# A fused pass over graph edges: hand-overs moved to later steps, and one of its one-hots compared on VectorE instead of transposed on TensorE

## The chip, the cores and the metric

The kernel runs on one core of a Trainium2 chip. The metric is the device time of one execution in microseconds, as the median of several runs. The engines are TensorE (PE in the profile; PEld is its weight load), VectorE (DVE), ScalarE (ACT), GpSimd (POOL) and SyncE (SP), which issues plain DMAs.

## The reference, cut to what matters

Two graph layers run over 3125 nodes with 256 features and 50,000 edges, which are sorted by destination. The first layer is an attention layer with its own softmax; the change doesn't touch it. The second layer does this for each edge, head by head (4 heads of 64):

```python
mod_k  = K[src] + 0.2 * rel_w[edge_relations]            # 64 relations, one 64-vector for all heads
scores = einsum('ehd,ehd->eh', Q[dst], mod_k) / 64 ** 0.5
seg_max = segment_max(scores, dst)
ex      = exp(scores - seg_max[dst])
denom   = segment_sum(ex, dst)
agg     = segment_sum(ex / denom[dst] * V[src], dst)
out     = layernorm(x + layernorm(where(deg > 0, agg, V) @ Wo + bo + x) * gamma + beta)
```

## The kernel before, in words

The nodes are cut into 25 windows of 128, which is one window for the 128 partitions. The edges are cut into 220 groups of 256 (two tiles of 128) such that all destinations of a group lie in one window. The stages run one after the other: `prepare`, `layer0_edges`, `layer0_sum`, `layer0_nodes`, `layer1_edges` (the fused pass, which the change edits), `layer1_nodes`.

The fused pass is a software pipeline that is written out by hand. Each engine has a function `step(r, b)` that does its part of step 20r + b. `pipeline` (L1007) calls it for 20 steps in straight code, for ten rounds of a hardware loop of 20 steps each, and for the steps that are left. A ring of 20 slots `kv` holds the gathered rows of keys and values, one slot for a group. Semaphore counts order everything; each engine works its own list strictly in order. In step n, with the lines of the profile:

- SP (L1101, L1102) loads for group n the destinations and relation numbers of its 256 edges, repeated over the partitions (`wide`, int16). It waits until the one-hots of group n - 4 are made.
- POOL (L1116) gathers the key and value rows of group n in two indirect DMAs. It waits until the sums of group n - 20, which had the same slot, are done.
- DVE makes the one-hots of group n + 2: `hot_t` (L1254), with window nodes on partitions and edges along the row, and `hot_r` (L1255), with relations on partitions. Then it adds the relation part to the keys (L1260), multiplies by the queries (L1265), does its part of the chain, adds the sums of an old group into the accumulator `acc` (L1279), and reduces the products to scores (L1270).
- PE multiplies `hot_r` with the relation table (`relations`, L1140), transposes `hot_t` into PSUM (L1144), which gives a one-hot with edges on partitions, does the sums of an old group (`sums`, L1152: this transposed one-hot times the scaled values), and fetches the queries of group n + 1 by `hot_t` times the query table (`queries`, L1133).
- ACT scales the values of group n - 15 by their weights (L1203, eight small operations) and copies the transposed one-hot from PSUM into the slot (L1222), over the keys, which are used up by then.

For each batch of ten groups there is a chain that finds the maximum of each segment. It is handed to and fro between PE, DVE and ACT, at positions 0 to 4 of the steps after the batch: `lay_out` (L1284), `in_tiles` (L1293 to L1298), `between_tiles` (L1305 to L1328), `from_other_tiles` (L1334 to L1340), `below_max` (L1344). After these come the weights (ACT, L1227) and `rescale` (L1355, L1356), which scales the sums of a window that goes on from the batch before. In the kernel before, PE does the transposes and small matmuls of a position in the same step in which DVE makes their input.

`add_group` and `queries` need the window number of their group. Each loads it from memory into a register of its engine (`value_load`), once for each group. Layer 0's sum pass already loads two window numbers at a time, packed as 25a + b, for its additions (L791 to L796), and takes them apart with register arithmetic. Three numbers say how many steps behind its load a group is scaled, summed and added: `WEIGH_LAG` 15, `SUM_LAG` 16, `ADD_LAG` 17.

Of the kernel before, what the change touches and what calls it, by code (L numbers as in the profile page):

```python
# [24 lines left out]
ALU = mybir.AluOpType  # L25
ACT = mybir.ActivationFunctionType
# [43 lines left out]
WEIGH_LAG, SUM_LAG, ADD_LAG = BATCH + 5, BATCH + 6, BATCH + 7  # L70
# [953 lines left out]
def layer1_edges(nc, i, t):  # L1024
# [10 lines left out]
    CHAIN = 31  # L1035
    with ExitStack() as ctx:
# [3 lines left out]
        rel_fifth = sb("rel_fifth", [RELS, HD], F32)  # L1040
# [30 lines left out]
        lane_row = sb("lane_row", [1, P], F32)  # L1071
        factor = sb("factor", [P, HEADS], F32)
# [3 lines left out]
        ps_h = psum("ps_h", [P, TPG, P])  # L1076
        ps_c = psum("ps_c", [P, 512])
        s = sems("rel_in rel_made set acc_zero at_set hots query_ready rel_ready with_rel multiplied scored turned hot_kept weighed scaled summed kept "
                 "chain rows_turned keys_kept ends_out carried factored maxed turn")
# [10 lines left out]
        with nc.Block() as block:  # L1090
# [31 lines left out]
            def _(pe):  # L1122
                mm, turn = nc.tensor.matmul, nc.tensor.transpose
                pe.wait_ge(s.rel_made, 1)

                def queries(r, b):
                    g, h = RING * r + b, b % SL
                    win = pe.value_load(t.dst_win[0:1, bass.ds(g, 1)], min_val=0, max_val=NW - 1)
                    query = t.table[:, bass.ds(win, 1), 0:D].rearrange("p a m -> p (a m)")
                    pe.wait_ge(s.hots, g + 1)  # L1130
# [5 lines left out]
                def relations(r, b):  # L1136
                    g, h = RING * r + b, b % SL
                    wait_count(pe, s.with_rel, g - 1)
                    for q in range(TPG):
                        last = mm(ps_r[b % 2][:, q, :], hot_r[:, h, q * P:(q + 1) * P], rel_fifth[:, :], start=True, stop=True)  # L1140
                    last.then_inc(s.rel_ready, 1)
                    wait_count(pe, s.hot_kept, g)
                    for q in range(TPG):
                        last = turn(ps_h[:, q, :], hot_t[:, h, q * P:(q + 1) * P], t.ident[:, :])  # L1144
                    last.then_inc(s.turned, 1)

                def sums(r, b, lag):
                    g, slot = RING * r + b - lag, (b - lag) % RING
                    pe.wait_ge(s.scaled, g + 1)
                    wait_count(pe, s.kept, g - 1)  # L1150
# [4 lines left out]
                def step(r, b):  # L1155
                    if live(r, b, 0):
                        relations(r, b)
                    if live(r, b, SUM_LAG):
                        sums(r, b, SUM_LAG)
                    if live(r, b, -1):  # L1160
                        queries(r if b < RING - 1 else r + 1, (b + 1) % RING)
                    at0 = chain_of(r, b, 0)
                    if at0:
                        k = at0[0]
# [474 lines left out]
```

## Time and profile before

| what | value |
|---|---|
| median of 3 runs | 2311.01 us (2305.14 to 2315.79) |
| the profiled execution | 2308.21 us |
| its span | 2306.5 us, 48115 instructions |
| busy over the span | PE 81%, PEld 57%, DVE 73%, ACT 53%, POOL 50% |
| steady part of the fused pass, 1300 to 2140 us | PE 84%, DVE 83%, ACT 56%, POOL 45% busy |

The profile is one execution. Times in the views are microseconds from the start of its span, unless marked ns. "Busy" is the time with at least one operation of the engine running. Operations of one engine overlap a little, so the time that an operation takes on an engine without idle time is the distance from its start to the next start, and not its own duration. A releaser named "issue" means that the engine's operation waited for nothing that the profile shows. PEclk is the granted clock of TensorE, where 1.00 is 2.4 GHz and 0.50 is 1.2 GHz.

### The profile page before, as it was taken

The numbers are of one execution on the slowest core, as the hardware profiler recorded it, in microseconds if no ns is written. First come the engines' busy times: TensorE is split into PE (matmuls) and PEld (weight loads), VectorE is DVE, ScalarE is ACT, GpSimd is POOL, SyncE is SP. The second block draws the span as 40 slices with busy tenths as digits, with TensorE's granted clock in tenths as the row PEclk, the third lists the DMA queues.
The fourth block names the chain that finished last, engine by engine and source line by source line (L and its number), as shares of the span: only waits on it lengthen the run. The fifth ranks groups of instructions, "written<-read, shape, count | busy, mean of one in ns | idle before, by whom it ended". The sixth has DMA issues, their size and how long they took to land. (4 is left out here: it accounts for less than half of the span.)

```text
span 2306.5 us, 48115 instructions
## 1 busy us (share of the span) xinstructions
PE 1861.3 (81%) x7418; PEld 1315.1 (57%) x7419; DVE 1689.3 (73%) x4853; ACT 1231.4 (53%) x4740; POOL 1157.9 (50%) x1660
## 2 busy tenths in 40 slices
PE   7689887887888709997877888887888888888586
PEld 5467666665665507665435665665665666566343
DVE  1994477777776729999707787888888888888467
ACT  2123587666776709997220455554555555555610
POOL 1000377777777759997006244444444444444072
PEclk8768899888888959999995788888798888888855
DMA  3034366555555419996237355565565555658321
GB/s 99 6 108 154 86 171 166 154 155 153 146 150 147 122 54 269 269 270 186 68 103 215 98 161 143 142 159 144 135 162 143 148 153 143 157 154 128 82 74 44
DMA packets 331370, 324.21 MB, mean 141 GB/s; under 512 B 96936, under 2 KB 290342, under 8 KB 331134
## 3 DMA queue, kind: packets, MB, share of 16 engines
q1 hardware_dynamic: 274942, 154.06, 27.1%
q0 software_dynamic: 56320, 169.13, 24.5%
q14 instruction: 91, 0.75, 0.1%
q8 instruction: 17, 0.28, 0.0%
HBM read 241.72 MB, written 87.98 MB: 143 GB/s over the span
## 5 line engine op out<-in xcount | busy, mean ns | idle before, releaser
L1116 POOL DMA_INDIRECT layer_edges_kv<-keys_and_values,layer_edges_at x440 | 419.4, 953 | 620.0 <-PE layer_edges_ps_s L1152 405.9
L674 POOL DMA_INDIRECT rows_by_src<-layer_edges_row,layer_edges_at x440 | 435.3, 989 | 223.5 <-issue 219.2
L1203 ACT ACTIVATE layer_edges_kv<-layer_edges_kv 128x64 f32<-128x64 f32 x1760 | 440.7, 336 | 1.1
L632 PE MATMUL layer_edges_ps_f<-all_table,layer_edges_hot 128*128 x880 | 282.7, 449 | 49.2 <-ACT layer_edges_row L659 47.9
L1152 PE MATMUL layer_edges_ps_s<-layer_edges_kv 128*128 128x264 f32 x880 | 278.4, 445 | 40.4 <-DVE all_acc L1279 31.0
L1133 PE MATMUL layer_edges_ps_q<-all_table,layer_edges_hot_t 128*128 x880 | 289.0, 460 | 20.8 <-DVE layer_edges_hot_r L1255 20.5
L764 PE MATMUL layer_sum_ps<-layer_sum_rhs,layer_sum_hot 128*128 128x260 f32 x880 | 220.8, 409 | 57.7 <-POOL layer_sum_rhs L732 57.7
L1222 ACT ACTIVATE layer_edges_kv<-layer_edges_ps_h 128x256 f32<-128x256 f32 x220 | 84.1, 382 | 335.7 <-DVE layer_edges_prod L1260 335.2
L625 PE MATMUL layer_edges_ps_a<-all_table,layer_edges_hot 128*128 128x100 f32 x880 | 213.9, 379 | 51.0 <-DVE layer_edges_terms L562 39.6
L1133 PEld LDWEIGHTS layer_edges_ps_q<-all_table,layer_edges_hot_t 128*128 128x128 f32 x880 | 195.3, 232 | 85.3 <-issue 51.2
L632 PEld LDWEIGHTS layer_edges_ps_f<-all_table,layer_edges_hot 128*128 128x128 f32 x880 | 176.8, 219 | 107.6 <-issue 85.3
L625 PEld LDWEIGHTS layer_edges_ps_a<-all_table,layer_edges_hot 128*128 128x128 f32 x880 | 166.2, 223 | 107.9 <-ACT layer_edges_hot L645 40.4
L764 PEld LDWEIGHTS layer_sum_ps<-layer_sum_rhs,layer_sum_hot 128*128 128x128 f32 x880 | 152.1, 191 | 126.4 <-issue 58.1
L1152 PEld LDWEIGHTS layer_edges_ps_s<-layer_edges_kv 128*128 128x128 f32 x880 | 170.9, 216 | 80.1 <-ACT layer_edges_kv L1203 44.4
L749 ACT ACTIVATE layer_sum_rhs<-layer_sum_rin,layer_sum_rhs 128x64 f32<-128x64 f32 x660 | 178.1, 332 | 0.0
L1140 PEld LDWEIGHTS layer_edges_ps_r<-layer_edges_rel_fifth,layer_edges_hot_r 64*128 64x128 f32 x880 | 134.9, 218 | 70.8 <-issue 61.4
L1279 DVE TENSOR_TENSOR all_acc<-all_acc,layer_edges_ps_s 128x264 f32 x220 | 94.4, 429 | 105.2 <-issue 77.6
L1260 DVE TENSOR_TENSOR layer_edges_prod<-layer_edges_kv,layer_edges_ps_r 128x512 f32<-128x512 f32 x220 | 148.4, 675 | 27.8 <-PE layer_edges_ps_r L1140 26.1
L1140 PE MATMUL layer_edges_ps_r<-layer_edges_rel_fifth,layer_edges_hot_r 64*128 64x64 f32 x880 | 167.7, 318 | 0.0
L1265 DVE TENSOR_TENSOR layer_edges_prod<-layer_edges_prod,layer_edges_ps_q 128x512 f32<-128x512 f32 x220 | 151.1, 687 | 7.5
L784 DVE TENSOR_SCALAR layer_sum_hot<-all_cols,layer_sum_rin 128x128 f32<-128x128 f32 x440 | 153.6, 389 | 0.0
L1270 DVE TENSOR_REDUCE layer_edges_score<-layer_edges_prod 128x8 f32<-128x512 f32 x220 | 149.7, 681 | 0.4
(275 smaller groups left out, 3110.0 us busy)
## 6 DMA issues: line engine op xcount, KB each, us to landing
layer_sum_rin<-rows_by_src SPq DMA_DIRECT2D x220, 264.0 KB, 3.2
layer_edges_wide<-edge_rows SPq DMA_DIRECT2D x220, 128.0 KB
layer_edges_wide<-edge_rows SPq DMA_DIRECT2D x220, 64.0 KB
rows_by_src<-prepare_neutral SPq DMA_DIRECT2D x50, 264.0 KB
rows_by_src<-layer_edges_row,layer_edges_at POOLq DMA_INDIRECT x440
layer_edges_kv<-keys_and_values,layer_edges_at POOLq DMA_INDIRECT x440, 3.6
layer_edges_wide<-edge_rows SPq DMA_DIRECT2D x220, 32.0 KB
layer_edges_edge<-edge_records SPq DMA_DIRECT2D x220, 8.0 KB
```

The source lines that it names most:

```text
L625: last = nc.tensor.matmul(ps_a[b % 2][:, q, 0:NW * HEADS], hot[:, b, 0, q * P:(q + 1) * P], t.table[:, :, HD:HEADS * FH:FH], start=True, s ...
L632: last = nc.tensor.matmul(ps_f[b % 2][:, q, 0:HEADS * FH], hot[:, b, 1, q * P:(q + 1) * P], feats, start=True, stop=True)
L674: pool.indirect_dma_start(t.rows_dram, bass.IndirectOffsetOnAxis(ap=at[:, b, q:q + 1], axis=0), row[:, b, q, :], None, bounds_check=NROWS - 1,
L749: last = nc.scalar.activation(rhs[:, b, 0, h * HD:(h + 1) * HD], rin[:, b, 0, h * HD:(h + 1) * HD], ACT.Copy, scale=rhs[:, b, 0, D + h:D + ...
L764: last = nc.tensor.matmul(ps[b % BANKS][:, 0:D + HEADS], hot[:, b, q, :], rhs[:, b, q, :], start=q == 0, stop=q == TPG - 1)
L784: last = nc.vector.tensor_scalar(hot[:, b, q, :], t.cols[:, :], rin[:, b, q, D + HEADS:D + HEADS + 1], None, ALU.is_equal)
L1116: pool.indirect_dma_start(kv[:, b, q, 0:KVROW], None, t.both_dram, bass.IndirectOffsetOnAxis(ap=at[:, b // BATCH, b % BATCH * TPG + q:b % ...
L1133: last = mm(ps_q[b % 2][:, q, :], hot_t[:, h, q * P:(q + 1) * P], query, start=True, stop=True)
L1140: last = mm(ps_r[b % 2][:, q, :], hot_r[:, h, q * P:(q + 1) * P], rel_fifth[:, :], start=True, stop=True)
L1152: last = mm(ps_s[slot % 2][:, 0:SLOTW - D], kv[:, slot, q, 0:P], kv[:, slot, q, D:SLOTW], start=q == 0, stop=q == TPG - 1)
L1203: last = nc.scalar.activation(v, v, ACT.Copy, scale=kv[:, slot, q, WT + h:WT + h + 1])
L1265: tt(prod[:, b % 2, :, :], prod[:, b % 2, :, :], ps_q[b % 2][:, :, :], ALU.mult).then_inc(s.multiplied, 1)
```

## The change

PE no longer transposes `hot_t`. DVE compares the edge's node number in its window, already kept with edges on partitions (`t.local`), with the column numbers, and writes the result straight into the slot; ACT copies nothing any more. The relation table is split into three bf16 parts whose sum is the float32 table, `hot_r` becomes bf16, and `relations` uses three bf16 matmuls for each tile. `queries` fetches for the step's own group and not for the next one. Window numbers are loaded in pairs. PE's part of each chain position comes one step later, after the queries and ahead of the sums, and the sums stand last in a step. DVE's part of the chain stays at its positions, except `rescale`, which goes from position 7 to 8. DVE and not ACT copies the keys of the chain out of PSUM, and ACT makes the weights and the rescaling factor at position 5. Sums and additions are one step later.

```diff
-WEIGH_LAG, SUM_LAG, ADD_LAG = BATCH + 5, BATCH + 6, BATCH + 7
+WEIGH_LAG, SUM_LAG, ADD_LAG = BATCH + 5, BATCH + 7, BATCH + 8
...
-        hot_r = sb("hot_r", [RELS, SL, GE], F32)
+        hot_r = sb("hot_r", [RELS, SL, GE], BF16)
+        rel3 = sb("rel3", [RELS, 3, HD], BF16)
...
                 def queries(r, b):
                     g, h = RING * r + b, b % SL
-                    win = pe.value_load(t.dst_win[0:1, bass.ds(g, 1)], min_val=0, max_val=NW - 1)
+                    if b % 2 == 0:
+                        pair[:] = [pe.value_load(t.dst_pair[0:1, bass.ds(RING // 2 * r + b // 2, 1)], min_val=0, max_val=NW * NW - 1)]
+                    win = pair[0] // NW if b % 2 == 0 else pair[0] % NW
...
                 def relations(r, b):
                     g, h = RING * r + b, b % SL
+                    pe.wait_ge(s.hots, g + 1)
                     wait_count(pe, s.with_rel, g - 1)
                     for q in range(TPG):
-                        last = mm(ps_r[b % 2][:, q, :], hot_r[:, h, q * P:(q + 1) * P], rel_fifth[:, :], start=True, stop=True)
+                        for part in range(3):
+                            last = mm(ps_r[b % 2][:, q, :], hot_r[:, h, q * P:(q + 1) * P], rel3[:, part, :], start=part == 0, stop=part == 2)
                     last.then_inc(s.rel_ready, 1)
-                    wait_count(pe, s.hot_kept, g)
-                    for q in range(TPG):
-                        last = turn(ps_h[:, q, :], hot_t[:, h, q * P:(q + 1) * P], t.ident[:, :])
-                    last.then_inc(s.turned, 1)
...
                 def step(r, b):
                     if live(r, b, 0):
                         relations(r, b)
-                    if live(r, b, SUM_LAG):
-                        sums(r, b, SUM_LAG)
-                    if live(r, b, -1):
-                        queries(r if b < RING - 1 else r + 1, (b + 1) % RING)
-                    at0 = chain_of(r, b, 0)
+                        queries(r, b)
+                    if chain_of(r, b, 1):
...
+                    if live(r, b, SUM_LAG):
+                        sums(r, b, SUM_LAG)
                 pipeline(pe, step)
...
-                    if live(r, b, 0):
-                        act.wait_ge(s.turned, RING * r + b + 1)
-                        act.wait_ge(s.with_rel, RING * r + b + 1)
-                        nc.scalar.activation(kv[:, b, :, 0:P], ps_h[:, :, :], ACT.Copy).then_inc(s.hot_kept, 1)
...
+                def edges_by_node(r, b):
+                    g = RING * r + b
+                    dve.wait_ge(s.with_rel, g + 1)
+                    tt(kv[:, b, :, 0:P], t.cols[:, :].unsqueeze(1).broadcast_to([P, TPG, P]),
+                       t.local[:, bass.ds(g * TPG, TPG)].unsqueeze(2).broadcast_to([P, TPG, P]), ALU.is_equal).then_inc(s.edge_hot, 1)
...
                 def add_group(r, b, lag):
                     g, slot = RING * r + b - lag, (b - lag) % RING
-                    win = dve.value_load(t.dst_win[0:1, bass.ds(g, 1)], min_val=0, max_val=NW - 1)
+                    if b % 2 == 0:
+                        half = RING // 2 * r + (b - lag) // 2
+                        pair[:] = [dve.value_load(t.dst_pair[0:1, bass.ds(half, 1)], min_val=0, max_val=NW * NW - 1)]
+                    win = pair[0] // NW if b % 2 == 0 else pair[0] % NW
...
-                    dve.wait_ge(s.keys_kept, k + 1)
+                    v.tensor_copy(key_row[:, :], ps_c[0:ROWS, P:2 * P]).then_inc(s.chain, 1)
...
-                    dve.wait_ge(s.factored, k + 1)
+                    dve.wait_ge(s.carried, k + 1)
                     v.tensor_copy(back[:, :], ps_c[0:ROWS, 320:322]).then_inc(s.chain, 1)
+                    v.tensor_copy(down_lane[:, :], ps_c[:, 324:324 + HEADS]).then_inc(s.chain, 1)
...
                     if live(r, b, 0):
+                        edges_by_node(r, b)
                         reduce(r, b)
```

## Rows read from the trace of the kernel before

**Rows 1.** Stretches: length, busy by engine (operations), PEclk, DMA share, GB/s.
```profile
1240.00:1260.00 20.00, 20.00 (x61) 14.26 (x60) 15.39 (x30) 2.31 (x6) 15.26 (x16) 0.50 0.85 242
1510.00:1515.00 5.00, 5.00 (x15) 3.74 (x14) 4.18 (x10) 3.22 (x13) 1.58 (x2) 0.52 0.51 137
1300.00:2140.00 840.00, 708.37 (x3126) 514.89 (x3124) 693.63 (x1833) 471.00 (x1853) 376.25 (x396) 0.87 0.60 148
```

**Rows 2.** Groups by line, 1300 to 2140 us: busy us, mean ns | idle before, releaser.
```profile
L1260 DVE TENSOR_TENSOR layer_edges_prod<-layer_edges_kv,layer_edges_ps_r 128x512 f32<-128x512 f32 x199 | 134.0, 674 | 13.2 <-PE layer_edges_ps_r L1140 11.5 <-DMA layer_edges_kv<-keys_and_values,layer_edges_at 1.4
L1279 DVE TENSOR_TENSOR all_acc<-all_acc,layer_edges_ps_s 128x264 f32 x199 | 85.4, 429 | 86.6 <-issue 75.3 <-DVE all_acc L1356 10.3
L1254 DVE TENSOR_SCALAR layer_edges_hot_t<-layer_edges_wide,all_win_lane 128x256 f32<-128x256 int16 x199 | 71.2, 358 | 29.0 <-issue 22.5 <-DMA layer_edges_wide<-edge_rows 3.7 <-PE layer_edges_ps_h L1144 2.7
L1116 POOL DMA_INDIRECT layer_edges_kv<-keys_and_values,layer_edges_at x396 | 377.1, 952 | 456.7 <-PE layer_edges_ps_s L1152 376.1 <-issue 80.6
```

**Rows 3.** Timeline of DVE, a plain step, then a rescale: start us, duration us.
```profile
1539.61 0.69 DVE L1265 TENSOR_TENSOR layer_edges_prod<-layer_edges_prod,layer_edges_ps_q 128x512 f32<-128x512 f32 x1
1540.52 0.43 DVE L1279 TENSOR_TENSOR all_acc<-all_acc,layer_edges_ps_s 128x264 f32 x1 [0.22 <-issue]
1540.87 0.68 DVE L1270 TENSOR_REDUCE layer_edges_score<-layer_edges_prod 128x8 f32<-128x512 f32 x1
1541.46 0.34 DVE L1254 TENSOR_SCALAR layer_edges_hot_t<-layer_edges_wide,all_win_lane 128x256 f32<-128x256 int16 x1
1541.72 0.34 DVE L1255 TENSOR_SCALAR layer_edges_hot_r<-layer_edges_wide,all_lane 64x256 f32<-64x256 int16 x1
1541.98 0.67 DVE L1260 TENSOR_TENSOR layer_edges_prod<-layer_edges_kv,layer_edges_ps_r 128x512 f32<-128x512 f32 x1
1542.69 0.69 DVE L1265 TENSOR_TENSOR layer_edges_prod<-layer_edges_prod,layer_edges_ps_q 128x512 f32<-128x512 f32 x1
...
1546.50 0.42 DVE L1355 TENSOR_TENSOR all_acc<-all_acc,layer_edges_factor 128x256 f32 x1
1546.85 0.15 DVE L1356 TENSOR_TENSOR all_acc<-all_acc,layer_edges_factor 128x4 f32 x1
1547.97 0.43 DVE L1279 TENSOR_TENSOR all_acc<-all_acc,layer_edges_ps_s 128x264 f32 x1 [0.97 <-DVE all_acc L1356]
```

**Rows 4.** Timeline of DVE in a step with `in_tiles`.
```profile
1521.64 0.29 DVE L1298 TENSOR_TENSOR layer_edges_top<-layer_edges_fwd,layer_edges_bwd 80x128 f32<-80x128 f32 x1
1522.64 0.43 DVE L1279 TENSOR_TENSOR all_acc<-all_acc,layer_edges_ps_s 128x264 f32 x1 [0.70 <-issue]
```

**Rows 5.** Single lines of code: register work on DVE's sequencer, min/median/max ns.
```profile
L1279 DVEq FUSED_REGOPS  x220: 57/57/64, 1294.0 to 2177.3; - x110
L796 DVEq FUSED_REGOPS  x220: 103/118/142, 864.0 to 1083.5; - x110
```

**Rows 6.** A single line of code, one-source DVE operation over 128 elements.
```profile
L1335 DVE TENSOR_SCALAR layer_edges_from_left<-layer_edges_key_row x22: 273/273/275, 1277.9 to 2152.9; 80x128 f32<-80x128 f32 x22
```

**Rows 7.** Waits of L1260, whole pass: us, times.
```profile
  PE layer_edges_ps_r L1140: 26.1, 32
```

**Rows 8.** Waits of DVE, 1300 to 2140 us: us in total, times, longest.
```profile
DVE layer_edges_prod L1260 <- PE layer_edges_ps_r L1140: 11.5, 16, 1.4
```

**Rows 9.** Timeline of PE at half clock, then at full clock.
```profile
1510.06 1.11 PE L1140 MATMUL layer_edges_ps_r<-layer_edges_rel_fifth,layer_edges_hot_r 64*128 64x64 f32 x4
1511.10 0.69 PE L1144 MATMUL layer_edges_ps_h<-all_ident,layer_edges_hot_t 128*128 128x128 f32 x2
1511.59 1.96 PE L1152 MATMUL layer_edges_ps_s<-layer_edges_kv 128*128 128x264 f32 x4
...
1515.03 0.66 PE L1140 MATMUL layer_edges_ps_r<-layer_edges_rel_fifth,layer_edges_hot_r 64*128 64x64 f32 x4
...
1517.96 0.66 PE L1140 MATMUL layer_edges_ps_r<-layer_edges_rel_fifth,layer_edges_hot_r 64*128 64x64 f32 x4
```

**Rows 10.** DMA issues: median us from issue to landing.
```profile
layer_edges_kv<-keys_and_values,layer_edges_at POOLq DMA_INDIRECT x440, 3.6
```

More of the change, by code:

```diff
@@ L1075, in layer1_edges @@
         ps_s = [psum(f"ps_s{b}", [P, 512]) for b in range(2)]
-        ps_h = psum("ps_h", [P, TPG, P])
         ps_c = psum("ps_c", [P, 512])
-        s = sems("rel_in rel_made set acc_zero at_set hots query_ready rel_ready with_rel multiplied scored turned hot_kept weighed scaled summed kept "
-                 "chain rows_turned keys_kept ends_out carried factored maxed turn")
+        s = sems("rel_in rel_made set acc_zero at_set hots query_ready rel_ready with_rel multiplied scored edge_hot weighed scaled summed kept "
+                 "chain rows_turned ends_out carried factored maxed turn")
         wide_in, = slot_sems("wide_in", SL)
@@ L1178, in step @@
                         mm(ps_c[0:1, 3 * ROWS:4 * ROWS], key_row[:, P - 1:P], one, start=True, stop=True).then_inc(s.ends_out, 1)
-                    at2 = chain_of(r, b, 2)
-                    if at2:
-                        k = at2[0]
-                        pe.wait_ge(s.chain, CHAIN * k + 21)
+                    if chain_of(r, b, 3):
+                        k = chain_of(r, b, 3)[0]
+                        pe.wait_ge(s.chain, CHAIN * k + 22)
                         for side in range(2):
@@ L1186, in step @@
                         mm(ps_c[:, 324:324 + HEADS], lane_row[:, :], down[:, :], start=True, stop=True).then_inc(s.carried, 1)
-                    at3 = chain_of(r, b, 3)
-                    if at3:
-                        k = at3[0]
-                        pe.wait_ge(s.chain, CHAIN * k + 28)
+                    if chain_of(r, b, 4):
+                        k = chain_of(r, b, 4)[0]
+                        pe.wait_ge(s.chain, CHAIN * k + 30)
                         turn(ps_c[:, 400:400 + ROWS], top[:, :], t.ident[0:ROWS, 0:ROWS]).then_inc(s.maxed, 1)
-                queries(0, 0)
+                    if live(r, b, SUM_LAG):
+                        sums(r, b, SUM_LAG)
                 pipeline(pe, step)
@@ L1241, in _ @@
                 dve.wait_ge(s.rel_in, 16)
-                ts(rel_fifth[:, :], rel[:, :], 0.2, None, ALU.mult).then_inc(s.rel_made, 1)
+                ts(rel[:, :], rel[:, :], 0.2, None, ALU.mult).then_inc(s.rel_made, 1)
+                dve.wait_ge(s.rel_made, 1)
+                v.tensor_copy(rel3[:, 0, :], rel[:, :]).then_inc(s.rel_made, 1)
+                dve.wait_ge(s.rel_made, 2)
+                tt(rel_rest[:, :], rel[:, :], rel3[:, 0, :], ALU.subtract).then_inc(s.rel_made, 1)
+                dve.wait_ge(s.rel_made, 3)
+                v.tensor_copy(rel3[:, 1, :], rel_rest[:, :]).then_inc(s.rel_made, 1)
+                dve.wait_ge(s.rel_made, 4)
+                tt(rel3[:, 2, :], rel_rest[:, :], rel3[:, 1, :], ALU.subtract).then_inc(s.rel_made, 1)
                 v.memset(fence[:, :], -BIG)
@@ L1323, in between_tiles @@
                     ts(place[:, :], last_key[:, 0, 0:1], 1.0 / KEY_UNIT, t.win_base[0:1, bass.ds(before, 1)], ALU.mult, ALU.subtract).then_inc(s.chain, 1)
-                    dve.wait_ge(s.chain, c + 19)
+                    dve.wait_ge(s.chain, c + 20)
                     stt(down[:, :], drop[:, :], 0.0, goes_on[:, :], ALU.min, ALU.mult).then_inc(s.chain, 1)
```

65 lines of the change are left out of this document (28 added, 37 removed).

## The prediction

> **What bounds the kernel now.** The change edits one stage, so I read the stretches first. From 1300 to 2140 us the fused pass runs evenly: 840 us for 199 steps, 4.22 us each. DVE is busy for 694 us and PE for 708 us of it, at a mean granted clock of 0.87 [rows 1]. Busy shares don't tell these two apart; the waits do. In the groups by line [rows 2], DVE waits for PE for 11.5 us in front of L1260 and 2.7 us in front of L1254, and for hardly anything else but itself: 75.3 + 10.3 us in front of L1279, where it loads a window number, and 22.5 us in front of L1254, seven stops of about 3 us, at the turn of the hardware loop. POOL stands for 376 us until PE has freed a slot, so the gathers have room. The order of time shows why DVE sets the pace [rows 3]: from one L1265 to the next are 3.08 us, and each start follows the one before directly, 0.59, 0.26, 0.26, 0.71 us, but for L1265 to L1279, which is 0.91. There L1265 was sent off, the load follows it in DVE's queue, and L1279 can't be addressed before it is back. An operation that waits for nothing starts 0.08 to 0.09 us ahead of the end of the one before (L1270 takes 0.68, and L1254 starts after 0.59), so L1279 could start after 0.60 us. The price of the load is thus 0.31 us in a plain step. Behind a chain operation, whose own wait blocks the queue, it is all exposed: L1298 takes 0.29 and could be followed after 0.21 us, and L1279 comes after 1.00 [rows 4].
>
> So I add up DVE's starts, and then what it waits for PE. The sum is made against the profiled execution, 2308.2 us, which is 2.8 below the median of the three runs, within their spread of 10.7.
>
> **DVE, part by part.**
>
> The compare in the slot is new: two f32 inputs from SBUF, one of them repeated along the row, 128x256, in each of 220 steps. L1355 has just this form, and the next start follows it after 0.35 us (0.345 as a mean of 21) [rows 3]. 220 x 0.345 = **+75.9 us**. Nothing lies beside it, since DVE has no idle time there for it. Its wait for L1260 is over when it comes. Behind it stands the reduction, for which only the chain waits.
>
> The loads: half of them go, those of the odd steps. Positions 1 and 3 of the chain are odd in each batch (20 each while multiplications run), and there 1.00 becomes 0.21: 40 x 0.79 = 31.6 us. Of plain odd steps there are 61, at 0.31: 18.9 us. Together **-50.5 us**. The rescale moves from an odd to an even position with its own load, and its add keeps the exposed second load (1.12 us from L1356 to L1279 [rows 3]), so it only changes places with a plain step, and gains nothing.
>
> In even steps the load is still exposed, and the register work behind it grows. L796, which already takes a pair apart, needs 118 ns where L1279 needs 57 [rows 5]: 101 x 0.06 = **+6.1 us**. In odd steps this work fits in the 0.60 us of L1265.
>
> The chain gets the copy of the keys, which the next operation waits for, and a copy of four columns. A one-source operation over 128 elements takes 0.27 us [rows 6] and a dependent one starts about 0.03 behind its end; the small one costs 0.08, a four-column operation being 0.15 long [rows 3]. 22 x 0.38 = **+8.4 us**, less whatever DVE waited for ACT's copy, which is nothing in these rows.
>
> `hot_r` in bf16: no row has a one-source operation with 16-bit input and output. L1335 takes 273 ns over 128 elements, and L1254, with the same kind of operands, 340 over 256 [rows 3, 6]: 67 ns for 128 elements, about 0.5 ns an element. L1265 with 512 elements could be followed after 0.60 us and L1355 with 256 is after 0.35, 1 ns an element, so the f32 form already runs at twice the plain rate. If the 16-bit form doubled that once more, each L1255 would save 0.067 us, 14.7 us in all; if it did nothing, 0. No row is nearer to one end, so I take the middle, **-7.3 us**, and keep both ends. The Trainium skill has a rule for this: "VectorE: DVE Perf Modes", section "What auto-detection actually checks", says that a one-source operation from SBUF to SBUF runs in its fourfold mode if input and output are 16 bits wide. By it the term is -14.7 and the sum 7.4 lower; the trace shows the twofold mode alone, in the 67 ns above.
>
> The stage's start has four more small operations on the relation table; DVE waits for the first one-hot's data there anyway. At the end, ACT's 80 scalings of the last batch set the pace as before, whatever the lags are.
>
> **What DVE waits for PE.** L1260 waited 26.1 us over the pass [rows 7], 11.5 of them in 16 waits of the steady part, the longest 1.4 [rows 8], so 14.6 in the steps before the sums begin. With the overlap lost each time and many short delays, the starts of all 218 pairs L1255 to L1260 stand 35 us above 0.26 each, about half before 1300 us (the first at 1234, the last at 2107 us). In those first steps PE is at half clock throughout, although busy all the time, and DVE starts 30 operations, five a step, in 20 us: 3.3 us for a step of relations, transposes and queries [rows 1]. DVE alone would need 2.5 (3.08 without the add: less 0.91 and 0.35, and 0.71 for a reduction that waits for L1265). With the compare it needs 2.8. PE loses the transposes, 0.49 us at half clock (L1144 to L1152 [rows 9]). The six bf16 matmuls stand against four f32 pieces that take 1.04 us at half clock (L1140 to L1144 [rows 9]): 1.5 us if each piece costs as much as an f32 one, 0.6 if much less. I take 0.9. PE then needs 2.7 and the wait goes: -15 us of the sum. In the steady part the long waits come where PE has fallen to 1.2 GHz (clock 0.52 from 1510 to 1515 us [rows 1]). A step takes it 4.97 us there, and 2.93 at full clock [rows 9], against DVE's 3.1. It will need about 4.3 at half clock (4.97 - 0.49 - 0.14), and DVE 3.1 or 3.4. The new order gives slack: PE starts the sums of step n behind DVE's add of step n - 1, as before, but then does the relations ahead of the queries, and the queries are needed 0.71 us later than the relations. One slow step fits in that, a second one doesn't. I take half of 17 us: -8. Together **-23 us**, between 0 and -35.
>
> PE's chain work comes a step later, so it finds DVE's part finished and DVE finds PE's. ACT is rid of its waits for DVE (the copy) and is ahead with the scalings. The later sums free a slot about one step later; a gather lands 3.6 us after its issue [rows 10], two issues take POOL 2.2, and three steps of 3 us lie between, so it is still in time. SP's wait is the same.
>
> **Sum:** 75.9 - 50.5 + 6.1 + 8.4 - 7.3 - 23 = +9.6, so 2318 us.
>
> **Rivals.**
>
> *Slower: TensorE at half clock keeps DVE waiting.* PE does less in a step and stands idle more, and its clock already falls after idle stretches. At 4.3 us for a step against 3.1 to 3.4 each slow plain step costs DVE 1.1 us beyond the first. If each of 20 steady batches has one such step more than I allow, that is +22, 2340 us. It decides from the point where a slow stretch lasts for two plain steps. For it: the slow stretches [rows 1, 9] were longer than one step. Against it: the long chain steps give PE time. The Trainium skill's "TensorE: Matmul & The Clock Gate", section "What's actually happening", says that the throttled state is the default and that activity releases it, which speaks against taking work off PE; the first steps here agree in part, being busy and yet at 0.50.
>
> *Faster: all the waits go and the 16-bit form is fast.* Then 75.9 - 50.5 + 6.1 + 8.4 - 14.7 - 35 = -9.8, and with the even steps' loads partly hidden 4 less: 2295 us. For it: slack of a full step. Against it: the half clock does not go away.
>
> *The change doesn't do what it says:* taking the pair apart could stall odd steps as long as the load did: +50, 2368 us. The 118 ns of L796 [rows 5] speak against it.
>
> *Gathers come late:* the later sums cost a wait at L1260. At 0.5 us in each steady step it would be +100 us; the 376 us in which POOL waits for slots speak against it.
>
> **How the numbers follow.** A measurement of this kernel can tell about 0.5%, 11.6 us, from no change. I give my forecast 0.47, half clock 0.25, all gained 0.21, register stall 0.04, late gathers 0.03. The forecast's own range is 2306 to 2328. For 8 in 10 it has to reach both main rivals: 2290 to 2345. Faster than 2299 gets 0.21, slower than 2323 gets 0.35 (the rivals' 0.32 and the forecast's upper edge), the rest 0.44.
>
> **What would show it.** In the trace after: the compare with 0.34 to 0.35 us to the next start (over 0.4: contention in SBUF); L1265 to the add at 0.60 in odd and 0.97 in even steps; `hot_r` at 0.34 us (no gain) or 0.27 (doubled); waits for `ps_r` or `ps_q` in front of the two multiplications below 12 us in sum; PEclk in the steady part near 0.87 (under 0.8: the half-clock rival); plain steps of 3.1 and 3.4 us in turn. The prediction is wrong if the loads are hidden in even steps too, or if DVE waits for PE more than before.

## The result, and the profile after

The kernel after takes 2294.31 us (median of 7 runs, 2290.44 to 2300.09) against 2311.01 (7 runs, 2300.41 to 2315.79): ratio 0.9939, 95% interval 0.9916 to 0.9963. The forecast was 2318, so it was wrong, in sign too; the time is where the rival "all the waits go and the 16-bit form is fast" had it (2295). The profiled span fell from 2306.5 to 2288.7 us.

First the stretches of [rows 1], in the kernel after; the columns are the same.

```profile
1240.00:1260.00 20.00, 16.78 (x69) 9.84 (x68) 19.66 (x47) 0.00 (x0) 15.34 (x16) 0.50 0.85 245
1510.00:1515.00 5.00, 4.49 (x19) 2.74 (x18) 4.46 (x19) 0.00 (x0) 1.00 (x2) 0.50 0.39 108
1300.00:2140.00 840.00, 643.99 (x3111) 419.29 (x3111) 746.20 (x2075) 391.43 (x1640) 370.28 (x388) 0.83 0.59 146
```

PE's busy time fell by 64 us, DVE's rose by 53. In the first stretch DVE now starts 47 operations in 20 us, not 30, though PE is at half clock there as before. The mean clock fell from 0.87 to 0.83.

The groups by line, 1300 to 2140 us, answer to [rows 2]: L1249 was L1260 (keys plus relation part), L1243 and L1244 are the two one-hots, L1259 is the new compare, L1117 the gather.

```profile
L1117 POOL DMA_INDIRECT layer_edges_kv<-keys_and_values,layer_edges_at x388 | 370.3, 954 | 448.7 <-PE layer_edges_ps_s L1155 374.8 <-issue 73.9
L1155 PE MATMUL layer_edges_ps_s<-layer_edges_kv 128*128 128x264 f32 x804 | 284.4, 486 | 113.8 <-DVE all_acc L1279 110.8 <-ACT layer_edges_kv L1198 1.1
L1249 DVE TENSOR_TENSOR layer_edges_prod<-layer_edges_kv,layer_edges_ps_r 128x512 f32<-128x512 f32 x197 | 132.4, 672 | 4.6 <-DMA layer_edges_kv<-keys_and_values,layer_edges_at 4.5
L1279 DVE TENSOR_TENSOR all_acc<-all_acc,layer_edges_ps_s 128x264 f32 x202 | 86.2, 427 | 50.8 <-issue 40.9 <-DVE all_acc L1359 6.9 <-PE layer_edges_ps_s L1155 1.2
L1259 DVE TENSOR_TENSOR layer_edges_kv<-all_cols,all_local 128x256 f32<-128x256 f32 x198 | 83.0, 419 | 0.0
L1243 DVE TENSOR_SCALAR layer_edges_hot_t<-layer_edges_wide,all_win_lane 128x256 f32<-128x256 int16 x195 | 74.2, 380 | 20.0 <-issue 14.9 <-PE layer_edges_ps_q L1137 5.1
L1244 DVE TENSOR_SCALAR layer_edges_hot_r<-layer_edges_wide,all_lane 64x256 bf16<-64x256 int16 x195 | 54.5, 280 | 0.0
```

PE isn't named in front of L1249 any more (it had 11.5 us there), and the idle time in front of the addition fell from 86.6 to 50.8. Over the whole pass only gathered rows are still waited for there, 4.5 us where it was 1.4, all of it in the pass's last 40 us (us in total, times, longest):

```profile
DVE layer_edges_prod L1249 <- DMA layer_edges_kv<-keys_and_values,layer_edges_at: 4.5, 4, 1.8
```

PE stands 110.8 us in front of the sums until DVE has added: DVE leads.

DVE in an odd and then an even plain step (the odd one from 1565.39, the even one from 1568.43), to be held against [rows 3]:

```profile
1565.39 0.69 DVE L1254 TENSOR_TENSOR layer_edges_prod<-layer_edges_prod,layer_edges_ps_q 128x512 f32<-128x512 f32 x1
1565.99 0.42 DVE L1279 TENSOR_TENSOR all_acc<-all_acc,layer_edges_ps_s 128x264 f32 x1
1566.34 0.42 DVE L1259 TENSOR_TENSOR layer_edges_kv<-all_cols,all_local 128x256 f32<-128x256 f32 x1
1566.67 0.68 DVE L1265 TENSOR_REDUCE layer_edges_score<-layer_edges_prod 128x8 f32<-128x512 f32 x1
1567.27 0.34 DVE L1243 TENSOR_SCALAR layer_edges_hot_t<-layer_edges_wide,all_win_lane 128x256 f32<-128x256 int16 x1
1567.53 0.27 DVE L1244 TENSOR_SCALAR layer_edges_hot_r<-layer_edges_wide,all_lane 64x256 bf16<-64x256 int16 x1
1567.72 0.67 DVE L1249 TENSOR_TENSOR layer_edges_prod<-layer_edges_kv,layer_edges_ps_r 128x512 f32<-128x512 f32 x1
1568.43 0.69 DVE L1254 TENSOR_TENSOR layer_edges_prod<-layer_edges_prod,layer_edges_ps_q 128x512 f32<-128x512 f32 x1
1569.42 0.43 DVE L1279 TENSOR_TENSOR all_acc<-all_acc,layer_edges_ps_s 128x264 f32 x1 [0.31 <-issue]
...
1571.87 0.69 DVE L1254 TENSOR_TENSOR layer_edges_prod<-layer_edges_prod,layer_edges_ps_q 128x512 f32<-128x512 f32 x1
```

The steps are 3.04 and 3.44 us long. The compare is followed after 0.33, L1244 after 0.19 (it was 0.26), and the add follows the multiplication after 0.60 and 0.99.

Last, PE at half clock, against [rows 9]:

```profile
1506.15 2.13 PE L1155 MATMUL layer_edges_ps_s<-layer_edges_kv 128*128 128x264 f32 x4
1508.22 0.50 PE L1146 MATMUL layer_edges_ps_r<-layer_edges_rel,layer_edges_hot_r 64*128 64x64 bf16 x6
1508.64 2.07 PE L1137 MATMUL layer_edges_ps_q<-all_table,layer_edges_hot_t 128*128 x4
```

Six bf16 matmuls take 0.42 us from start to start, where four f32 ones took 1.04.

To compare kernels I add, over the whole pass, the distance from each DVE start to the next and book it to the later operation. From the first key addition to the last it is 914.0 us before and 902.4 after:

| booked to | before | after | difference | forecast |
|---|---|---|---|---|
| compare | | 77.8 | +77.8 | +75.9 |
| reduction | 79.4 | 73.8 | -5.6 | 0 |
| window addition | 169.5 | 127.8 | -41.7 | -44.4 |
| chain | 207.7 | 216.5 | +8.8 | +8.4 |
| key addition | 94.0 | 48.3 | -45.6 | -30.3 |
| multiplication by the queries | 155.3 | 154.7 | -0.5 | 0 |
| `hot_t` | 148.7 | 139.1 | -9.6 | 0 |
| `hot_r` | 59.5 | 64.4 | +4.8 | 0 |

The rows add up to -11.7, to their rounding. With -1.7 at the pass's ends and -4.4 in stages that weren't edited this makes -17.8, the difference of the spans. What lies outside the sum is 1392.4 us before and 1386.3 after, and between 1385.0 and 1398.7 in all the traces of this document, so these 6.1 us aren't shown to come from the change. In the key addition's -45.6, 14.7 are the faster `hot_r` in front of it (220 x 0.067); 30.9 are waits, with the overlap lost at each: what stands above the usual distance (0.263 us before, 0.196 after) falls from 36.4 to 5.4 us, and in the first 18 steps from 16.0 to nothing.

### The profile page after: what moved, and what is told of

It is laid out like the page before. It is cut to its first block and busy times, and to the rows that moved or that the text cites. A ratio compares the mean times of both kernels' runs of the same rounds, so it can differ in the third digit from the quotient of the medians.

```text
span 2288.7 us, 47082 instructions
## 1 busy us (share of the span) xinstructions
PE 1777.7 (78%) x7418; PEld 1204.3 (53%) x7419; DVE 1746.8 (76%) x5121; ACT 1140.7 (50%) x4498; POOL 1156.5 (51%) x1660
## 5 line engine op out<-in xcount | busy, mean ns | idle before, releaser
L1117 POOL DMA_INDIRECT layer_edges_kv<-keys_and_values,layer_edges_at x440 | 420.6, 956 | 608.8 <-PE layer_edges_ps_s L1155 399.0
L1198 ACT ACTIVATE layer_edges_kv<-layer_edges_kv 128x64 f32<-128x64 f32 x1760 | 422.4, 333 | 0.0
L1155 PE MATMUL layer_edges_ps_s<-layer_edges_kv 128*128 128x264 f32 x880 | 308.2, 483 | 121.8 <-DVE all_acc L1279 114.2
L632 PE MATMUL layer_edges_ps_f<-all_table,layer_edges_hot 128*128 x880 | 277.5, 443 | 52.1 <-ACT layer_edges_row L659 51.1
L1137 PE MATMUL layer_edges_ps_q<-all_table,layer_edges_hot_t 128*128 x880 | 313.7, 489 | 4.0 <-DVE layer_edges_prod L1254 2.4
L1155 PEld LDWEIGHTS layer_edges_ps_s<-layer_edges_kv 128*128 128x128 f32 x880 | 185.8, 231 | 204.9 <-issue 135.7
L1205 ACT ACTIVATE layer_edges_kv<-layer_edges_shifted 128x80 f32<-128x80 f32 x22 | 7.4, 337 | 518.7 <-DVE layer_edges_shifted L1346 518.7
L1137 PEld LDWEIGHTS layer_edges_ps_q<-all_table,layer_edges_hot_t 128*128 128x128 f32 x880 | 184.3, 232 | 39.5 <-issue 6.1
L1249 DVE TENSOR_TENSOR layer_edges_prod<-layer_edges_kv,layer_edges_ps_r 128x512 f32<-128x512 f32 x220 | 147.9, 672 | 4.6 <-DMA layer_edges_kv<-keys_and_values,layer_edges_at 4.5
L573 DVE TENSOR_REDUCE layer_edges_row<-layer_edges_terms 128x8 f32<-128x216 f32 x220 | 118.6, 539 | 32.4 <-DVE layer_edges_at_f L552 23.7
L659 ACT ACTIVATE layer_edges_row<-layer_edges_ps_f 128x256 f32<-128x256 f32 x440 | 142.8, 380 | 0.0
```

The lines of the kernel that those rows point to most:

```text
L632: last = nc.tensor.matmul(ps_f[b % 2][:, q, 0:HEADS * FH], hot[:, b, 1, q * P:(q + 1) * P], feats, start=True, stop=True)
L1117: pool.indirect_dma_start(kv[:, b, q, 0:KVROW], None, t.both_dram, bass.IndirectOffsetOnAxis(ap=at[:, b // BATCH, b % BATCH * TPG + q:b % ...
L1137: last = mm(ps_q[b % 2][:, q, :], hot_t[:, h, q * P:(q + 1) * P], query, start=True, stop=True)
L1155: last = mm(ps_s[slot % 2][:, 0:SLOTW - D], kv[:, slot, q, 0:P], kv[:, slot, q, D:SLOTW], start=q == 0, stop=q == TPG - 1)
L1198: last = nc.scalar.activation(v, v, ACT.Copy, scale=kv[:, slot, q, WT + h:WT + h + 1])
```

## The experiments

All ratios are to the kernel before on the same chip; "the pass" is the sum above. A sum belongs to the profiled execution, which in e1, e3 and e5 was the longest of its kernel, 5 to 11 us above the median. Two questions were open. Does DVE's sum of starts set the time? And what took the waits for PE away: PE's new order, or its lighter work?

**e1: the kernel after, with the one-hot turned on PE.** All else of the change stays.

```diff
...
+                    for q in range(TPG):
+                        last = turn(ps_h[:, q, :], hot_t[:, h, q * P:(q + 1) * P], t.ident[:, :])
+                    last.then_inc(s.turned, 1)
...
+                        nc.scalar.activation(kv[:, b, :, 0:P], ps_h[:, :, :], ACT.Copy).then_inc(s.edge_hot, 1)
...
-                        edges_by_node(r, b)
```

> The changed kernel, but the one-hot with edges on partitions is again transposed on PE (after the queries) and copied by ACT; order of PE's step, bf16 relations, pairs and lags as in the change. Theory A (DVE's starts are the time, and the new order of PE's step is what took DVE's waits away): the compare's 72 us go, waits of DVE for PE stay below 10 us, about 2225 us. Theory B (the waits went because PE lost the transposes and the f32 relations): with the transposes back PE needs 2.6 us a step at full clock and about 4.8 at half, DVE waits 30 us or more in front of its two multiplications, 2250 us or more.

Measured: 2229.57 us, ratio 0.9652 (0.961 to 0.9694). The pass takes 839.7 us, 62.7 less than after. Its waits of DVE for PE and for the gathers (from 1222 to 2150 us):

```profile
DVE all_acc L1288 <- PE layer_edges_ps_s L1160: 15.5, 19, 1.5
DVE layer_edges_prod L1258 <- DMA layer_edges_kv<-keys_and_values,layer_edges_at: 11.9, 9, 3.6
DVE layer_edges_prod L1263 <- PE layer_edges_ps_q L1138: 2.4, 6, 0.5
```

Of the 15.5 us in the first row 13 or more lie behind the last key addition (2073 us), in the stage's last steps, where the kernel before has such waits too, from 2157 to 2177 us. So without the compare on DVE the rest of the change is worth 3.5%, and PE can do the turning under the new order, beside bf16 relations, with 2.4 us of waits at the multiplications. PE, with more to do, even keeps its clock: 1.00 from 1240 to 1260 us and 0.88 from 1300 to 2120, against 0.50 and 0.82 after.

**e2: the work of after in PE's old order.** One group in each round of the loop takes its window number from a register that wasn't loaded for it, so its queries can come from another window; the work is the same. The later lags and the compare on DVE stay.

```diff
                     if live(r, b, 0):
                         relations(r, b)
-                        queries(r, b)
...
+                    if live(r, b, SUM_LAG):
+                        sums(r, b, SUM_LAG)
+                    if live(r, b, -1):
+                        queries(r if b < RING - 1 else r + 1, (b + 1) % RING)
```

> The changed kernel with PE's step in its old order (relations, sums, queries of the next group, chain work in the same step as DVE makes its input); the work itself is that of the change. Theory A (order): DVE's waits for PE return for the most part, 20 us or more, 2314 us. Theory B (less work on PE): they stay below 8 us, 2294 to 2300 us.

Measured: 2300.74 us, ratio 0.9966 (0.9944 to 0.9988), the pass 908.2.

```profile
DVE layer_edges_prod L1251 <- DMA layer_edges_kv<-keys_and_values,layer_edges_at: 6.7, 6, 2.5
DVE layer_edges_prod L1251 <- PE layer_edges_ps_r L1146: 0.5, 2, 0.3
```

The waits for PE stay away in the old order as well, once PE is rid of the transposes and of the f32 relations. So the new order isn't needed beside the lighter work (e2), and the transposes needn't go beside the new order (e1). Neither cause stood alone: e1 keeps the bf16 relations, e2 keeps the DVE step that the compare has made longer, and no run has the new order with PE's whole old work.

**e3: the kernel before, with only the compare moved to DVE.**

```diff
-                        last = turn(ps_h[:, q, :], hot_t[:, h, q * P:(q + 1) * P], t.ident[:, :])
...
+                        edges_by_node(r, b)
```

> The kernel before, with only the one-hot compared on DVE in place of the transposes and ACT's copy; everything else as before. Sum of DVE's starts: +72 to +76 for the compare, nothing else on DVE. Theory A: waits for PE shrink only where a longer DVE step covers them, 35 to about 20: 2311 + 74 - 15 = 2370 us. Theory B: they go altogether: 2350 us.

Measured: 2349.76 us, ratio 1.0171 (1.0127 to 1.0216), so +39.5 us. The compare takes 78.0 us of the pass; 21.4 come back at the key addition, where the wait for PE is 9.7 us and not the 26.1 of [rows 7], and 5.1 and 8.7 at the reduction and `hot_t`; the addition takes 6.0 more. PE has lost its transposes here as well, so this run doesn't part the longer DVE step from PE's lighter one.

```profile
DVE layer_edges_prod L1253 <- PE layer_edges_ps_r L1140: 9.7, 20, 1.3
```

**e4: the kernel after, with DVE loading each group's number.**

```diff
-                    if b % 2 == 0:
-                        half = RING // 2 * r + (b - lag) // 2
-                        pair[:] = [dve.value_load(t.dst_pair[0:1, bass.ds(half, 1)], min_val=0, max_val=NW * NW - 1)]
-                    win = pair[0] // NW if b % 2 == 0 else pair[0] % NW
+                    win = dve.value_load(t.dst_win[0:1, bass.ds(g, 1)], min_val=0, max_val=NW - 1)
```

> The changed kernel with DVE loading the window number for each group (PE still in pairs). Sum of starts: 61 plain odd steps at 0.31, 40 chain steps at 0.7, less 0.1 in 101 even steps: +19 + 28 - 8 = +39, 2333 us. The rival (the load has cover now, as the compare stands behind it): below +10.

Measured: 2335.92 us, ratio 1.012 (1.0075 to 1.0165), 41.6 above after; the addition's sum goes from 127.8 to 169.0, and no other moves by more than 4.3. The pairs are worth 41, near the 44.4 that the forecast gave them.

**e5: the kernel after, with the compare made on ACT.**

```diff
+                        for q in range(TPG):
+                            last = nc.scalar.activation(away[:, b % 2, q, :], t.cols[:, :], ACT.Abs, scale=-1.0,
+                                                        bias=t.local[:, bass.ds(g * TPG + q, 1)])
...
+                        nc.scalar.activation(kv[:, b, :, 0:P], away[:, b % 2, :, :], ACT.Relu, bias=t.ones[:, 0:1], scale=-1.0).then_inc(s.edge_hot, 1)
...
-                        edges_by_node(r, b)
```

> The kernel after, with the one-hot by edges made by ACT (four Abs of column minus place, one Relu of one minus that) and not by DVE; the 0.34 us comparison is gone from DVE's steps. Theory 1 (DVE's sum of start-to-start times sets the pass, the comparison costs what it takes minus what it covers): DVE loses 200 x 0.34 = 68 to 78 us less some 5 for the reduction's wait, so 2294 - 65 to 72 = 2222 to 2230 us, about the time of the version that turns on PE (2229.6). PE has less work than there, so if PE's work were still worth something it would be below 2225. Rival: ACT's five instructions per step take over (ACT busy above 0.75 of the pass), or sums wait for the late one-hot: 2250 us or more, and the key addition or reduction shows longer gaps.

Measured: 2231.83 us, ratio 0.9661 (0.9617 to 0.9704); the pass takes 838.9 us, e1's within 1. (It is two Abs and a Relu for each group, not the four Abs that the expectation says.) ACT is busy for 634 of 820 us, and costs DVE nothing. e1 and e5 stand together although PE's work differs, so PE's work was worth nothing there; the compare on DVE was worth 64 us.

**e6: the kernel before, with only the pairs and the longer lags.**

```diff
-WEIGH_LAG, SUM_LAG, ADD_LAG = BATCH + 5, BATCH + 6, BATCH + 7
+WEIGH_LAG, SUM_LAG, ADD_LAG = BATCH + 5, BATCH + 7, BATCH + 8
...
+                    win = pair[0] // NW if b % 2 == 0 else pair[0] % NW
```

> The kernel before, with only DVE's loads of window numbers paired (one load for two groups) and the lags of sums and addition 17 and 18. Theory 1: the add row falls as from before to after (169.5 to 127.7), -42 us, less what turns into waits for PE, whose order and work are the old ones: PE waits were 26 us in front of the key addition and grow to no more than twice that, so 2310 - 42 + 0 to 25 = 2268 to 2293. Rival (PE is the bound of the old kernel whenever DVE gets shorter): the whole 42 turn up in front of the key addition, 2305 to 2311.

Measured: 2275.78 us, ratio 0.986 (0.9814 to 0.9907). The addition loses 38.1 us, the key addition takes 14.3 back. Less than half of that is PE: its waits grow from 26.1 to 31.6 us, those for gathered rows from 1.4 to 11.9. So even with the old order, PE's whole work and a short DVE step, PE gets back some 6 us of 38, and DVE still leads.

```profile
DVE layer_edges_prod L1260 <- PE layer_edges_ps_r L1140: 31.6, 37, 2.5
DVE layer_edges_prod L1260 <- DMA layer_edges_kv<-keys_and_values,layer_edges_at: 11.9, 8, 2.8
```

**e7: the kernel after, with the pair's load at the head of the even step.**

```diff
-                    if b % 2 == 0:
-                        half = RING // 2 * r + (b - lag) // 2
-                        pair[:] = [dve.value_load(t.dst_pair[0:1, bass.ds(half, 1)], min_val=0, max_val=NW * NW - 1)]
...
                 def step(r, b):
+                    if live(r, b, ADD_LAG) and b % 2 == 0:
+                        half = RING // 2 * r + (b - ADD_LAG) // 2
+                        pair[:] = [dve.value_load(t.dst_pair[0:1, bass.ds(half, 1)], min_val=0, max_val=NW * NW - 1)]
```

> The kernel after, with the load of a pair's window numbers moved from in front of the even step's window addition to the head of the same step. Theory 1 with the load seen as a fixed stall of DVE's sequencer behind the instruction in flight: in front of the one-hots the sequencer has nothing running that hides it either, so nothing changes, 2294 +- 6. Rival: the 0.4 us between the even and the odd addition (1.01 against 0.61) is exposed only because it stands directly behind the reduction's wait; at the head of the step it is hidden, 100 x 0.4 = -40 us, 2254.

Measured: 2256.82 us, ratio 0.9778 (0.9732 to 0.9823). My theory was wrong here and the rival right. An even plain step of this kernel on DVE:

```profile
1557.58 0.42 DVE L1276 TENSOR_TENSOR all_acc<-all_acc,layer_edges_ps_s 128x264 f32 x1
1557.92 0.42 DVE L1259 TENSOR_TENSOR layer_edges_kv<-all_cols,all_local 128x256 f32<-128x256 f32 x1
1558.26 0.68 DVE L1265 TENSOR_REDUCE layer_edges_score<-layer_edges_prod 128x8 f32<-128x512 f32 x1
1558.85 0.52 DVE L1243 TENSOR_SCALAR layer_edges_hot_t<-layer_edges_wide,all_win_lane 128x256 f32<-128x256 int16 x1
1559.29 0.27 DVE L1244 TENSOR_SCALAR layer_edges_hot_r<-layer_edges_wide,all_lane 64x256 bf16<-64x256 int16 x1
...
1560.18 0.69 DVE L1254 TENSOR_TENSOR layer_edges_prod<-layer_edges_prod,layer_edges_ps_q 128x512 f32<-128x512 f32 x1
1560.79 0.42 DVE L1276 TENSOR_TENSOR all_acc<-all_acc,layer_edges_ps_s 128x264 f32 x1
```

The add follows after 0.61 now, in even steps too, so the 0.39 us of the old place are gone, and behind a chain operation 0.58 or more is saved. At its new place the load costs nothing in a plain step: `hot_t` starts 0.59 behind the reduction, as without it. (The 0.44 from `hot_t` to `hot_r` in these rows isn't its price. Half of the even steps have at most 0.27 there, and distances over 0.35 are no rarer in the kernel after, 35 of 98 even steps against 26 here.) The addition's sum falls from 127.8 to 77.9; `hot_t` takes 10.1 back, of which 7.7 stand at the eight turns of the loop, where the load comes right behind.

**e8: the kernel after, with `hot_r` in f32 and one f32 relation product.**

```diff
-        hot_r = sb("hot_r", [RELS, SL, GE], BF16)
+        hot_r = sb("hot_r", [RELS, SL, GE], F32)
...
-                        for part in range(3):
-                            last = mm(ps_r[b % 2][:, q, :], hot_r[:, h, q * P:(q + 1) * P], rel3[:, part, :], start=part == 0, stop=part == 2)
+                        last = mm(ps_r[b % 2][:, q, :], hot_r[:, h, q * P:(q + 1) * P], rel[:, :], start=True, stop=True)
```

> The kernel after, with the relation one-hot stored in f32 and the relation product as one f32 matmul per tile and not three bf16. Theory 1: the row of the relation one-hot to the key addition goes from 0.19 back to 0.26 us, 200 x 0.07 = +14.7 us; PE's relations go from 0.42 to about 1.04 us at half clock, inside PE's slack, no wait: 2294 + 15 = 2309. Rival: PE's 0.6 us per step at half clock reach DVE in the first 18 steps and wherever the clock is low, waits for PE in front of the key addition of 10 to 20 us more: 2320 to 2330.

Measured: 2317.1 us, ratio 1.0029 (1.0005 to 1.0052), 20.8 above after by the ratios, between the two. The pass grows by 23.3: 18.5 at the key addition (the usual distance is back at 0.26), 4.8 at the multiplication, where the queries come late:

```profile
DVE layer_edges_prod L1253 <- PE layer_edges_ps_q L1137: 5.3, 13, 1.2
```

**e9: the kernel after, with a loop body of 40 steps.** The hardware loop makes nine turns and so goes back eight times (the text ahead of the forecast says ten rounds, and the expectation eight turns; both are off). In e9 it makes four and goes back three times.

```diff
-    with eng.Fori(1, NG // RING - 1) as r:
-        for b in range(RING):
-            step(r, b)
+    with eng.Fori(0, (NG // RING - 2) // 2) as i:
+        for half in range(2):
+            for b in range(RING):
+                step(2 * i + 1 + half, b)
+    for b in range(RING):
+        step(NG // RING - 2, b)
```

> The kernel after, with a hardware loop of 4 turns of 40 steps each in place of 8 turns of 20 (the last 20 steps of the middle part are written out behind it). Theory 1 (each turn of the loop costs DVE a gap of 2.7 to 3.8 us in front of the first one-hot, 0.6 in a plain step, so some 2.4 us beyond): at least four gaps fewer, 20.6 to about 10 us, 2294 - 10 to 12 = 2283. Rival: the gap is the refill of the gathers and edge lists, which come every 20 steps whatever the loop does: the same eight gaps, 2294 +- 5.

Measured: 2278.51 us, ratio 0.988 (0.9863 to 0.9898), the pass 13.5 us shorter than after. All its stops at the loop's turn are these three:

```profile
1455.44 0.35 DVE L1246 TENSOR_SCALAR layer_edges_hot_t<-layer_edges_wide,all_win_lane 128x256 f32<-128x256 int16 x1 [2.15 <-issue]
1622.93 0.42 DVE L1246 TENSOR_SCALAR layer_edges_hot_t<-layer_edges_wide,all_win_lane 128x256 f32<-128x256 int16 x1 [2.56 <-PE layer_edges_ps_q L1140]
1789.93 0.35 DVE L1246 TENSOR_SCALAR layer_edges_hot_t<-layer_edges_wide,all_win_lane 128x256 f32<-128x256 int16 x1 [2.12 <-issue]
```

The stops belong to the turn, not to the refills. The second is put down to PE by the profile and is as long as the others.

**e10 to e12: what the others point to, together.** e10 is e1 with e7's load, e11 is e5 with it, e12 is e11 with e9's body; their diffs are those above.

> The kernel of e1 (one-hot by edges turned on PE) with the pair load at the head of the even step, as in e7. Theory 1 (DVE's sum still sets the pass; e7 took 37 us off after): 2230 - 37 = 2193, DVE's add row 78 us. Rival (with DVE this short PE or the gathers come next): the waits for the query product, the sums and the gathered rows, 2.4 + 15.5 + 11.9 us in e1, grow by 15 us or more in all, 2208 or above.

> The kernel of e5 (one-hot by edges made on ACT) with the pair load at the head of the even step. Theory 1: 2232 - 37 = 2195. PE has a third less work than in e10, so: if PE is the next bound, this one is faster than e10 by over 8 us; if the gathers are, both stand alike, with 20 us or more of waits for gathered rows; if neither, both are at 2193 to 2195.

> The kernel of e11 with the loop body of 40 steps. Theory 1: e11 less what e9 takes off, so 2195 - 11 = 2184. Rival (gathers bound by then): no gain over e11, waits for gathered rows up by as much as the turns give back.

Measured: 2193.88 us (ratio 0.951, 0.949 to 0.9531), 2192.86 (0.9515, 0.9487 to 0.9544) and 2173.32 (0.9424, 0.9407 to 0.9441). e10 and e11 have the same pass, 806.4 us, with PE's work unlike: neither PE nor ACT is the bound. Late gathered rows cost no more than in e1. This is e12:

```profile
DVE all_acc L1289 <- PE layer_edges_ps_s L1159: 13.4, 11, 1.5
DVE layer_edges_hot_t L1256 <- issue: 13.3, 15, 3.6
DVE layer_edges_prod L1262 <- DMA layer_edges_kv<-keys_and_values,layer_edges_at: 11.7, 9, 2.4
```

The early load isn't free here as it is in e7, where the compare stands ahead of the reduction: in the plain even steps of e10 and e11 `hot_t` starts 0.72 to 0.73 behind the reduction, not 0.60. The longer body takes 21.0 us off the pass here, not 11: a turn that has the load behind it stops DVE for 3.8 to 4.5 us, and five are gone. e12 is the fastest kernel, 5.8% under before and 5.2% under after.

## Why the prediction was wrong

*What held.* That DVE sets the pace and its starts can be added up: e4, e5, e10 and e11 came within 4 us of sums made in this way, e9 within 5; e12 missed its sum by 11. The compare (+77.8 for +75.9), the loads with the register work (-41.7 for -44.4; odd steps 0.60 and even ones 0.99 were forecast as 0.60 and 0.97, but odd chain steps still take 0.33, not 0.21, and the 0.12 between them is about the register work of [rows 5], which I had counted in even steps only) and the chain (+8.8 for +8.4) were right in mechanism and size. Late gathers cost 4.5 us, not 100, and a register stall did not come. Neither of the two signs of being wrong came: the even steps' loads aren't hidden, and DVE waits less for PE.

*The step that failed is the term "What DVE waits for PE", which I put at -23.* It was -30.9. I had kept half of the steady waits, on the ground that "one slow step fits in that, a second one doesn't". The waits are gone altogether, and the trace bears the ground out; what it doesn't bear out is that second slow steps come. The tightest plain place of the trace after, at a granted clock of 0.50, begins with an addition that ends at 1833.06:

```profile
1833.20 2.10 PE L1155 MATMUL layer_edges_ps_s<-layer_edges_kv 128*128 128x264 f32 x4 [2.61 <-DVE all_acc L1279]
1835.23 0.50 PE L1146 MATMUL layer_edges_ps_r<-layer_edges_rel,layer_edges_hot_r 64*128 64x64 bf16 x6
1835.66 2.07 PE L1137 MATMUL layer_edges_ps_q<-all_table,layer_edges_hot_t 128*128 x4
1837.53 1.97 PE L1155 MATMUL layer_edges_ps_s<-layer_edges_kv 128*128 128x264 f32 x4
1838.18 0.69 DVE L1254 TENSOR_TENSOR layer_edges_prod<-layer_edges_prod,layer_edges_ps_q 128x512 f32<-128x512 f32 x1
```

PE starts the sums 0.14 us behind the addition's end, and 4.53 us later the next queries are done, at 1837.73; DVE comes for them at 1838.18. So one slow step fits, with 0.4 us to spare where the addition is that of an even step, and some 0.8 where it is an odd one's. A PE step at half clock takes 4.33 us from sums to sums (the forecast's 4.3 was good). Two in a row would need 0.14 + 4.33 + 4.53 = 9.0 us, and DVE takes 5.1 + 3.4 or 5.5 + 3.0, about 8.5: a second plain one wouldn't fit. It never came. Behind the first 20 steps 33 steps run wholly at 0.50 from their sums to the end of their queries; only five times do two of them follow each other, and each time they are those of positions 3 and 4 of a batch, where a step takes DVE 4.5 to 6.6 us. What failed is thus how often I let a second slow plain step happen (estimated at half the waits, measured never), not what it would cost. e8 bears this out: its f32 relations add 0.6 us to a slow step, more than the 0.4 to spare, and waits for the queries come, 13 of them and 5.3 us. Of the 30.9 us the profile puts 26.1 down to PE by name; I take the rest for lost overlap and short delays, which no view shows.

The slower rival (0.25), which I had made the likelier of the two, failed on its condition: no slow stretch covered two plain steps. The clock did fall, to 0.83 over the steady part, and was 0.50 where it had been 0.52 [rows 1], but not under the 0.8 that I had named as its sign. The first steps, which I had read as agreeing in part with activity releasing the clock, don't: PE is busy for all of 20 us at 0.50 [rows 1].

*The value of `hot_r`.* I took the middle, -7.3, for a quantity that has only two values; it was -14.7, the full doubling, 0.19 us to the next start where there was 0.26. The Trainium skill's "VectorE: DVE Perf Modes", section "What auto-detection actually checks", gives the fourfold mode to a one-source operation with 16 bits in and out; by that rule, the trace agrees. e8 gives it back.

*Not in the sum:* -9.6 at `hot_t`. Of this 5.2 stand at the eight turns of the loop (30.6 us in sum before, 25.4 after) and 3.9 at two late edge lists at the end of the pass, which the trace after doesn't have. No part of the change can be named for it. In e3 and e6, two different edits of the kernel before, the sum of `hot_t` is 140.0 and 141.0 and not 148.7, with turns of 26.0 and 27.3 us and no late list at the end. So some 8 us go with either edit, or stand in the one profiled execution of the kernel before alone; the medians, which differ by 16.7 us, speak for the first. The cause stays open. Also not in the sum: the reduction's wait for the multiplication, which the compare now covers in the first steps (-5.6), `hot_r` starting late where `hot_t` is drawn out (+4.8), and -6.1 outside the pass.

From the forecast's +9.6 to the measured -17.8: -7.9 waits, -7.4 `hot_r`, -9.6 `hot_t`, -5.6 reduction, +1.9 compare, +2.7 loads, +0.4 chain, +4.8 start of `hot_r`, -0.5 multiplication, -6.1 ends and other stages; -27.3 of 27.4. The miss is thus made of several terms, of which the wait and `hot_r` are understood (-15.3), and `hot_t` and what lies outside the pass (-15.7) are not.

*And what the change is worth in parts.* Everything but the compare on DVE takes 80 us off (e1). The compare gives 64 of it back, because it lies on the only engine that has no room. The price of the compare is not a constant: in the kernel before it is 40 (e3), as of its 78.0 us 21.4 come back at the key addition, where DVE waited for PE, and 5.1 at the reduction.

## What to carry to other kernels

When one engine leads, add up its start-to-start distances, book each to the later operation, and for another engine's worst step measure the slack, from the end of what lets it start to the leader's need of its result; then count in the trace how often two worst steps follow each other, and on which of the leader's steps they fall. A term that can only be one of two values belongs into two cases, not into their middle. Work goes to the engine that has room, even if it takes longer there: 235 us of ACT (134.2 + 100.6 from 1300 to 2140 us in e5) were cheaper than 78 us of DVE.

## What the runs showed that I had not expected

- A load of a register is hidden or exposed by its place. In front of an addition whose address it gives it cost 0.39 us in a plain step, at the head of the step nothing behind compare and reduction (e7, 37 us in all) and 0.13 behind the reduction alone (e10, e11).
- PE's clock didn't follow the amount of its work in a simple way: in the first steps it was 0.50 with PE busy for 16.8 of 20 us (after) and 1.00 with 14.7 (e1).
- The turn of a loop stops DVE for 2.7 to 3.8 us in the kernel after (3.4 to 4.3 before) where a plain step has 0.6, and for 3.7 to 4.6 when a load comes right behind it (e7, e10 to e12).
